# A third tree by row, operands in PSUM, a split down product and another prologue

### Which function is being tuned?

```python
x = x + attn(layernorm(x))            # x: (2, 4096, 512)
x = x + ffn(layernorm(x))

def attn(x):                          # unit(f) = f / (|f| + 1e-8), in the Fourier domain
    query, keys, values = (ifft(unit(fft(x @ W.T + b))).real for W, b in ((Wq, bq), (Wk, bk), (Wv, bv)))
    s = cumsum(ifft(fft(keys) * fft(values)).real, axis=1)
    return ifft(fft(s) * conj(fft(query))).real

def ffn(x):                           # 8 trees of depth 7, 255 nodes each
    logits = x @ W_in.T + b_in
    acts = silu(logits)
    # in each tree walk from the root: right where logits > 0, else left, down to a leaf
    # keep the 8 activations on the path, zero the others
    return (acts * path_mask) @ W_out.T
```

### What was edited?

- Three trees go by row (13 dense columns, six fetches a block).
- The normalised rows of the feed-forward layer (`xn2`) stand in the PSUM banks of the inverse transform, and the silu writes back into the logits' bank. The sums of the leaves begin in PSUM as a copy of the residual (`total`), and the last add writes `y`.
- Logits of trees 4 to 7 wait for the low part of the activations instead of the silu.
- The down product runs over trees 0 to 5 for both halves, and then over trees 6 and 7.
- The inverse transform waits for all leaf dots; leaf adds and results of a block come in the next step on VectorE.
- Projections go in the order keys, values, query; GpSimd binds, fetches, and then scales the query. The prologue is written in another order, with the query's scaling behind the products.

```diff
-GATHERED = (0, 1)
+GATHERED = (0, 1, 2)
-Q, K, V, G_IN, G_OUT = range(5)
+K, V, Q, G_IN, G_OUT = range(5)
-        xn2 = take(J * D).rearrange("p (j d) -> p j d", j=J)
+        take(J * D)
-        acts = take(HELD * 2 * T).rearrange("p (r t) -> p r t", r=HELD)
-        y = fetched[:, 0, :, 0:D]
+        y = fetched[:, LEAVES - 1, :, 0:D]
+        xn2 = [bank_i[j][:, :] for j in range(J)]
+        total = [bank_l[2 + j][:, :] for j in range(J)]
...
             def logits(i, t, c):
                 if c == 0 and t >= 4:
-                    pe.wait_ge(act_ready, TREES * i + t - 3)
+                    pe.wait_ge(a_lo_ready, TREES * i + t - 3)
                 elif c == 0 and (not isinstance(i, int) or i):
                     if t < J:
                         pe.wait_ge(y_ready, J * (i - 1) + t + 1)
                     else:
-                        pe.wait_ge(act_ready, TREES * (i - 1) + 5 + t)
+                        pe.wait_ge(leaf_added, LEAVES * i)
...
             def transform_back(i):
-                for j in range(J):
-                    pe.wait_ge(x1_ready, J * i + j + 1)
+                pe.wait_ge(x2t_ready, 16 * J * (i + 1))
+                pe.wait_ge(leaf_dot_ready, LEAVES * (i + 1))
+                for j in range(J):
                     inverse_transform(j)
...
             # TensorE's step
                 if attn:
+                    project(n, K)
+                    project(n, V)
                     project(n, Q)
-                    project(n, K)
-                    project(n, V)
...
-                down(i, 0)
-                down(i, 1)
+                down(i, 0, range(0, 6))
+                counts(i, 6)
+                counts(i, TREES - 1)
+                if attn:
+                    nyquist_sums(n)
+                down(i, 1, range(0, 6))
+                down(i, 0, range(6, TREES))
+                down(i, 1, range(6, TREES))
                 if attn:
                     transform_back(i)
...
             # ScalarE
+            def begin_total(i, j):
+                act.wait_ge(a_lo_ready, TREES * i + 7 + j)
+                act.activation(total[j], x1[:, j, :], ACT.Copy).then_inc(total_begun, 1)
             def silu(i, t):
-                    ins = act.activation(acts[:, t % HELD, c * T:(c + 1) * T], bank_l[t % 4][:, c * T:(c + 1) * T],
+                    ins = act.activation(bank_l[t % 4][:, c * T:(c + 1) * T], bank_l[t % 4][:, c * T:(c + 1) * T],
...
             # GpSimd's step
-                    sum_squares(n, Q)
-                    add_eps(n, Q)
                     sum_squares(n, K)
                     sum_squares(n, V)
                     add_eps(n, K)
-                    q_unit(n)
+                    sum_squares(n, Q)
+                    add_eps(n, Q)
                     bind(n)
-                fetch(i, 1)
-                fetch(i, 0)
+                for g in range(LEAVES):
+                    fetch(i, g)
                 if attn:
+                    q_unit(n)
                     unbind(n)
...
             # VectorE
             def act_low(i, t):
-                                         in0=acts[:, t % HELD, 0:wide * T].rearrange("p (c t) -> p c t", c=wide),
+                                         in0=bank_l[t % 4][:, 0:wide * T].rearrange("p (c t) -> p c t", c=wide),
             def leaf_dots(i, g):
-                    ins = dve.scalar_tensor_tensor(out=row, in0=row, scalar=1.0, in1=xn2[:, j, :], op0=ALU.mult,
+                    ins = dve.scalar_tensor_tensor(out=row, in0=row, scalar=1.0, in1=xn2[j], op0=ALU.mult,
             def leaf_add(i, g):
-                    ins = dve.scalar_tensor_tensor(out=x1[:, j, :], in0=fetched[:, g, j, ROW_OUT:ROW_OUT + D],
-                                                   scalar=leaf_act[:, g, j:j + 1], in1=x1[:, j, :], op0=ALU.mult,
+                    to = y[:, j, :] if g == LEAVES - 1 else total[j]
+                    ins = dve.scalar_tensor_tensor(out=to, in0=fetched[:, g, j, ROW_OUT:ROW_OUT + D],
+                                                   scalar=leaf_act[:, g, j:j + 1], in1=total[j], op0=ALU.mult,
...
             # VectorE's step, after
+                if begun:
+                    leaf_add(i - 1, 0)
+                    leaf_add(i - 1, 1)
+                residual_of(i, 0)
+                residual_of(i, 1)
+                stats2(i)
+                normalise2(i)
+                low2(i)
+                if begun:
+                    leaf_add(i - 1, 2)
+                    result(i - 1, 0)
+                    result(i - 1, 1)
+                if attn:
+                    kv_denominator(n)
+                    kv_inverse(n, 0)
+                decide(i, 0)
...
+                leaf_dots(i, 2)
```

More of the change, by code:

```diff
@@ L310, in build, with steps @@
         out_v = out.rearrange("(b j p) d -> b p j d", j=J, p=P)
-        def steps(eng, first, step):
+        def steps(eng, first, step, last=None):
             first()
@@ L323, in steps @@
             step(NB - 1, False, False)
+            if last is not None:
+                last()
         def chunks(flat):
@@ L384, in step @@
                 normalised, copied, loaded = held(J * (n + 1)), held(16 * (n + 1)), held(16 * (n + 1))
-                residual, first, second = held(J * i + J), held(J * i + 1), held(J * i + 2)
-                projected, classified = held(6 * n + 6), held(TREES * i)
+                residual = held(J * i + J)
+                projected, classified = held(6 * n + 6), held(TREES * (i + 1))
                 split1 = [held(J * (n + 1) + j + 1) for j in range(J)]
+                split2 = [held(J * n + j + 1) for j in range(J)]
+                results = [held(J * i + j + 1) for j in range(J)]
                 if attn:
@@ L398, in step @@
                     sp.dma_start(xa, x_v[n + 1]).then_inc(x_loaded, 16)
[L399 to L410, removed]
                     for j in range(J):
@@ L416, in step @@
                         transpose(j, xt, xt_ready)
-                for j, have in enumerate((first, second)):
+                if attn:
+                    for j in range(J):
+                        sp.wait_ge(consts_done, 1)
+                        sp.wait_ge(logit_full, classified)
+                        sp.wait_ge(xn2_lo_ready, split2[j])
+                        transpose(j, x2t, x2t_ready)
+                for j in range(J):
                     sp.wait_ge(consts_done, 1)
-                    sp.wait_ge(y_ready, have)
+                    sp.wait_ge(y_ready, results[j])
                     sp.dma_start(out_v[i][:, j, :], y[:, j, :]).then_inc(y_stored, 16)
@@ L568, in leaf_rows_of, with down @@
                     for j in range(J):
-                        mm = pe.matmul(bank_i[0][:, J * g + j:J * g + j + 1], on_leaf[:, g, j * P:(j + 1) * P],
+                        mm = pe.matmul(bank_p[0][:, J * g + j:J * g + j + 1], on_leaf[:, g, j * P:(j + 1) * P],
                                        leaf_id[:, g:g + 1], start=True, stop=True)
                 mm.then_inc(leaf_row_full, 1)
-            def down(i, j):
+            def down(i, j, trees):
                 tok = slice(j * P, (j + 1) * P)
-                if isinstance(i, int) and i == 0:
+                if isinstance(i, int) and i == 0 and trees[0] == 0:
                     pe.wait_ge(wout_hi_done, PIECES)
                     pe.wait_ge(wout_lo_done, PIECES)
-                pe.wait_ge(act_ready, TREES * i + 5 + j)
-                for t in range(TREES):
+                if trees[0] == 0:
+                    pe.wait_ge(a_lo_ready, TREES * i + 5 + j)
+                for t in trees:
                     if j == 0:
-                        if t == 3:
-                            counts(i, TREES - 1)
                         pe.wait_ge(a_lo_ready, TREES * i + t + 1)
@@ L721, in high, with high2, odd_copy @@
                     act.activation(xn_pair[:, j, 0, :], xn[:, j, :], ACT.Copy).then_inc(done, 1)
+            def high2(n, j):
+                act.wait_ge(ln2_done, J * n + j + 1)
+                act.activation(xn_pair[:, j, 0, :], xn2[j], ACT.Copy).then_inc(xn2_hi_ready, 1)
+            def begin_total(i, j):
+                act.wait_ge(a_lo_ready, TREES * i + 7 + j)
+                act.activation(total[j], x1[:, j, :], ACT.Copy).then_inc(total_begun, 1)
+            def odd_copy(n, j):
+                if not isinstance(n, int) or n:
+                    act.wait_ge(x1_unfolded, J * (n - 1) + j + 1)
+                act.wait_ge(idft_full, J * n + j + 1)
+                act.activation(odd[:, j, :], bank_i[j][:, COS_ODD.start:SIN_ODD.stop],
+                               ACT.Copy).then_inc(odd_ready, 1)
             def evac_re(n, q):
@@ L732, in evac_im @@
                 act.wait_ge(proj_full, 6 * n + 2 * q + 2)
-                if q == Q and (not isinstance(n, int) or n):
+                if q == 0 and (not isinstance(n, int) or n):
                     act.wait_ge(sp_rows_full, n)
@@ L820, in win_high @@
                 if c == 0:
```

(246 more changed lines are left out.)

243 lines of the change are left out of this document (111 added, 132 removed).

### What did one profiled run look like?

One profiled execution on the slowest core, in us unless ns is written; L12 is line 12 of the kernel. 1 busy time (PEld: TensorE's weight loads), 2 busy tenths in 40 slices (PEclk: granted clock), 3 DMA queues, 4 the chain that ended last, 5 costly groups with the idle time before them and its releaser, 6 DMA issues.

```text
span 1899.9 us, 40007 instructions
## 1 busy us (share of the span) xinstructions
PE 1846.0 (97%) x14488; PEld 1389.5 (73%) x14488; DVE 1548.9 (82%) x2938; ACT 1117.4 (59%) x2151; POOL 943.0 (50%) x737
## 2 busy tenths in 40 slices
PE   8499999999999999999999999999999999999978
PEld 6478777778777778877777877777877777787755
DVE  4888888888888888888888888888888888888783
ACT  5666565566565556656556656556655555665643
POOL 1254445564445565444556445556544556545450
PEclk9799999999999999999999999999999999999999
DMA  8032232222133222223222213322223322222312
GB/s 288 12 87 79 68 100 92 74 88 88 55 100 100 70 85 88 73 82 100 79 87 87 85 59 100 98 68 88 88 59 96 100 77 77 88 69 86 89 56 67
DMA packets 181785, 163.18 MB, mean 86 GB/s; under 512 B 140161, under 2 KB 140801, under 8 KB 181761
## 3 DMA queue, kind: packets, MB, share of 16 engines
q1 hardware_dynamic: 163328, 95.48, 17.0%
q0 software_dynamic: 18432, 67.38, 10.7%
HBM read 95.72 MB, written 16.78 MB: 59 GB/s over the span
## 4 chain that ended last, share of the span: by engine, by line
PE 90%; DVE 2%; DMA 1%; ACT 1%; issue 0%; SPq 0%; DVEq 0%; ACTq 0%
PE bank_l L532 31%; PE bank_l L589 30%; PE bank_p L482 23%; PE bank_l L542 3%; PE bank_i L482 2%; DMA arena<-xn_pair 1%; PE bank_i L553 1%; PE bank_i L560 0%; SPq L341 0%; DVE xn_pair L1126 0%; DVE arena L1239 0%; ACT xn_pair L721 0%; ACT arena L794 0%; PE bank_i L559 0%; DVE arena L1249 0%
## 5 line engine op out<-in xcount | busy, mean ns | idle before, releaser
L532 PE MATMUL bank_l<-arena,win_mem 128*128 128x256 f16 x5376 | 625.1, 273 | 16.5 <-DMA arena<-xn_pair 16.5
L589 PE MATMUL bank_l<-wout_mem,arena 128*128 128x512 f16 x2688 | 593.4, 379 | 0.0
L532 PEld LDWEIGHTS bank_l<-arena,win_mem 128*128 128x128 f16 x5376 | 525.0, 98 | 80.5 <-DMA arena<-xn_pair 15.1
L482 PE MATMUL bank_p<-arena,wf_hi 128*128 128x256 f16 x3072 | 505.8, 273 | 2.7 <-ACT arena L740 2.7
L589 PEld LDWEIGHTS bank_l<-wout_mem,arena 128*128 128x128 f16 x2688 | 260.6, 98 | 308.8 <-DVE arena L1226 11.7
L482 PE MATMUL bank_p<-arena,wf_lo 128*128 128x256 f16 x1536 | 419.0, 273 | 0.0
L985 POOL TENSOR_TENSOR arena<-arena 128x512 f32<-128x512 f32 x96 | 121.8, 1269 | 553.1 <-ACT arena L749 553.1
L482 PEld LDWEIGHTS bank_p<-arena,wf_hi 128*128 128x128 f16 x3072 | 299.6, 98 | 37.6 <-ACT arena L740 3.0
L1226 DVE SCALAR_TENSOR_TENSOR arena<-arena,s_act 128x512 f16<-128x512 f32 (+1 forms) x256 | 238.7, 942 | 80.4 <-ACT arena L804 66.3
L794 ACT ACTIVATE arena<-bank_l,bias_in,s_logit 128x256 f32<-128x256 f32 x448 | 229.2, 554 | 121.4 <-PE bank_l L542 121.0
L1219 DVE TENSOR_SCALAR dec<-bank_l,thr,off 128x256 bf16<-128x256 f32 x256 | 136.0, 542 | 92.5 <-PE bank_l L532 91.0
(11 more groups left out here) (175 smaller groups left out, 2500.6 us busy)
## 6 DMA issues: line engine op xcount, KB each, us to landing
arena<-in_x SPq DMA_DIRECT2D x32, 512.0 KB, 3.5
arena<-arena SPq DMA_DIRECT2D x32, 512.0 KB, 2.9
out<-arena SPq DMA_DIRECT2D x64, 256.0 KB, 2.1
wout_mem<-in_w_in_t SPq DMA_DIRECT2D x1, 3584.0 KB, 16.1
arena<-in_w_out_t SPq DMA_DIRECT2D x1, 3584.0 KB, 13.8
arena<-xn_pair SPq DMA_TRANSPOSE x128, 2.8
arena<-in_leaf_rows,leaf_row POOLq DMA_INDIRECT x128, 5.7
win_mem<-in_wq SPq DMA_DIRECT2D x1, 1024.0 KB, 7.5
```

The source lines that it names most:

```text
L482: mm = pe.matmul(bank, a, b, start=(n == 0), stop=(n == len(pairs) - 1))
L532: mm = pe.matmul(bank_l[t % 4][:, c * T:(c + 1) * T], a[:, k, w:w + P], x2t[:, :, b, k, :], start=(c == 0 and k == 0 and m == 0), stop=((t ...
L589: mm = pe.matmul(bank_l[j][:, :], a[:, m, tok], w[:, m, :], start=(m == 0 and a is a_hi and w is wout_hi), stop=(m == DENSE - 1 and a is a ...
```

### How long did it take before?

| profiled execution | before |
| --- | --- |
| its own time, us | 1902.03 |
| span, us | 1899.9 |
| TensorE busy, us | 1846.0 (97%) |
| VectorE busy, us | 1548.9 (82%) |
| ScalarE busy, us | 1117.4 (59%) |
| GpSimd busy, us | 943.0 (50%) |
| logit products, 5376 | 625.1 us |
| down products, 2688 | 593.4 us |
| share of the logit, down and projection products in the chain that ended last | 31%, 30%, 23% |

### What did the forecast say?

TensorE, busy for 97% of the span, was taken to bound the kernel. 1904.8 - 80 + 30 - 15 gave about 1840 us, lowered to 1832 us as the new waits may be smaller; range 1803 to 1868 us.

### What happened to the run time?

New time over old: 0.9613, so faster.

The changed kernel takes 1831.07 us against 1904.74 us before: a ratio of 0.9613, 95% interval 0.9597 to 0.9628, or 73.7 us less. The profiled execution after took 1829.27 us with a span of 1827.4 us.

What follows compares the result with a forecast made beforehand.

Steps and rivals of the forecast that it cites:

- The products that fall away: In each block's logits and down product, one dense column fewer saves 2.5 us net, 80 us over 32 blocks.
- Dots and low parts with an operand in PSUM escape GpSimd: On VectorE, dots avoid 1.63 us instead of 0.68 us, about paying for two new dots and two adds a block.
- New waits of 1 us a block: In each block, logits waiting for the low part and GpSimd's longer chain give back 1 us, about 30 us overall.
- 15 us from the prologue: In the prologue, where TensorE idles, putting keys and values first starts the binding sooner and saves 15 us.
- No gain in the last block's normalise chain: In the last block nothing hides the normalise chain, so no gain is expected there.
- The way to the other side: Slow dots ahead of each block's inverse transform lose 2.1 us net a block, about 1960 us; chance of slower 0.06.

### Why was the prediction right, and where it was off?

The time, 1831.07 us, is 1 us from the forecast of 1832 us. The main mechanism was right, but that the number is so close is luck: the prologue gave some 10 us less than forecast, the new waits took some 10 us less, and a gain of 7.9 us was not in the sum. The main cause of the 73.7 us is the 18 products that each block no longer makes: with the third tree's leaf column dense again (two trees by row), so that these products are back while everything else of the change stays in place, the kernel takes 1890.88 us, and logits and down product of a block together take 2.57 us more.

- *The products that fall away, 2.5 us a block net of the new leaf products, all on the path.* Right. Measured: 1.30 us in the logits, 1.27 us in the down product, 0.05 us lost to the leaf products. With two trees by row TensorE is busy for all of the steady stretch, so each product counts in full.
- *Dots and low parts with an operand in PSUM escape GpSimd, which about pays for VectorE's new work.* Right in kind, and it more than pays. With the rows in PSUM a dot takes 680 ns and VectorE has less work than before, 1507.8 us against 1548.9 us. With the normalised rows back in SBUF a dot takes 1613 ns on average in the middle of the run, and the kernel 1937.93 us, slower than before the change. So the place of the rows is the condition of the gain. (For the low parts, 637 ns on average instead of 942 ns, no run puts the operand back.) The dots agree with the Trainium skill, page "SBUF — State Buffer", section "Who interferes with whom": a VectorE instruction with two SBUF inputs contends with a GpSimd instruction that reads SBUF, and one with at most one SBUF input, outside the two-port modes, does not. The rows of dots, 680 ns with one SBUF input and 1613 ns with two, bear it out.
- *New waits of 1 us a block, about 30 us.* Too large, and put at the wrong place. The forecast named the logits' wait for the low part and GpSimd's longer chain; TensorE waits for neither in the steady blocks. The counts wait, because the eighth tree's decision stands behind a pair of leaf dots and a small product on VectorE: 0.65 us a block, about 20 us. With the decision alone moved ahead of them the kernel takes 1813.30 us, 0.9526 of the time before instead of 0.9613, a difference of 0.0087 x 1904 = 17 us.
- *15 us from the prologue.* Three times too large. The first inverse transform starts 10.3 us sooner, at 77.13 us instead of 87.41 us, of which 8.0 us are idle time of TensorE that fell away (31.4 to 23.4 us). But the first block takes 64.64 us instead of 61.12 us, although it has 2.6 us less of products. With two trees by row, where the first block has all its products, 5.0 us are left at the end of it. What the forecast missed is that a part of the weights' preparation was moved behind the first inverse transform. In the first block TensorE now waits 3.0 us for VectorE's decisions and 1.3 us for a low part, and its idle time grows from 2.7 to 4.8 us; that the preparation makes these waits is read from the order on VectorE, and no run tests it. The low clock moves along too: the prologue and the first block were granted 0.87 and 0.96 before, and 0.93 and 0.93 after.
- *No gain in the last block's normalise chain.* Right: before its logits TensorE waits 14.7 us, where it waited 14.1 us.
- *The way to the other side, 2.1 us net lost in each block to colliding dots.* It did not happen, but a loss like it is what happens without the rows in PSUM. Most steady blocks then take 58.0 us, 1.6 us more than before, and not by way of the inverse transform as the forecast had it: the eighth decision comes late, TensorE idles for 2.4 us, and in 26 of 29 steady blocks its clock falls behind that.

The terms as written came to about 1840 us, and 8 us were taken off because the waits might be smaller. That allowance was about right, with 20 us of waits instead of 30 us. The prologue gave 10 us less than its 15 us; what made up for most of that is a gain of 7.9 us in the steady blocks (1635.33 us to 1627.48 us with two trees by row) that was not in the sum and whose cause no run isolates.

### What carries over to other kernels?

Where VectorE and GpSimd both work through SBUF, look for the spread within one group of instructions: the same dot at 0.68 and at 1.63 us is the sign that it collides. In this kernel the place of one operand, in PSUM instead of SBUF, was worth 64.6 us with the eighth decision ahead of the dots, about as much as the third tree (59.8 us). When work moves from a bound engine to one with slack, place it behind whatever the bound engine waits for next; here two dots in front of one short decision cost about 17 us. A gain in a prologue is only counted at the end of the first full block.

### What was not expected of the hardware?

- A VectorE product of 128x2 elements (L1249, both inputs in SBUF) takes 0.15 us where GpSimd runs nothing beside it, but 0.73 us in the block shown above, and 1.44 us with the rows in SBUF, when a GpSimd product of 1.27 us runs beside it. In the first block of the kernel after it takes 3.02 us, and two GpSimd products start and end within that time. Each time it ends 0.03 or 0.04 us after a GpSimd product: a small operation can wait as long as a large one and, in the first block, for products that start after it.
- With the rows in SBUF, 28 of the 29 steady blocks have a wait of 2.4 us for the eighth decision. In 26 of them it was followed by a lower granted clock (0.90 over the rest of one block), and the down products took 18.0 to 18.5 us instead of 16.85 us. In two the same wait was not followed by it, and the down products took 16.83 us. With the rows in SBUF and the eighth decision ahead of the dots, a wait of 1.2 us at about the same place was not followed by it either: the clock of those steady blocks is 1.00.
- In the kernel after, the seventh decision starts up to 1.85 us after VectorE was free. In one steady block it starts 0.02 us after the semaphore update of the logit products that it needs, but that update comes 39.34 us into the block, and their record ends at 34.92 us. Whether the record or the update is late was not settled.
